# Where causal attention's q, k and v projections are computed: in the attention phase, or inside the scan before it

### What is the reference?

```python
# x: (4, 512, 512); T = 512 steps, B = 4 rows, D = 512
trace = scan(rk4_step, (cond, cond), drive=x)          # 512 steps, 4 stages each
# a stage: i_couple = tanh(q) @ coupling.T;  dq = q - q**3/3 - p + drive + i_couple + bias
qkv = einsum('bse,oe->bso', trace, Wqkv_w) + Wqkv_b    # 16 heads of 32
q, k = rotary(qkv[0]), rotary(qkv[1]);  v = qkv[2]
x = x + softmax(q @ k.T / sqrt(32) + causal_mask) @ v
x = x + ffn_sign(cond2(x, cond))                       # adaLN attention and FFN, then a sign-weight FFN
```

### What does the change do?

In the scan, the 12 tiles of Wqkv are loaded and turned behind the stages of steps 8 to 31, split by ScalarE and GpSimd into two float16 parts, and kept; the ada products move to steps 32 to 55. The trace is kept in another scale. For each chunk of 64 steps GpSimd splits the states into two float16 parts during the first 8 steps of the next chunk, and in 48 of that chunk's steps one product of 256 columns stands behind each stage of three steps in four: 12 groups of 12 products a chunk, taken by ScalarE at the fourth step. q and k, with bias and key scale, are stored twice, once with the halves of each head swapped; v is stored by token. The last chunk is split by VectorE and projected after the scan. The causal phase no longer projects: it loads q or k and its swapped copy, rotates and splits them, and loads and splits v. Projection, swap matmuls and splitting of the trace are gone from it.

```diff
-ADA_AT, ADA_PER, ADA_SLOTS = 16, 3, 4
+ADA_AT, ADA_PER, ADA_SLOTS = 32, 3, 4
+TURN_AT, CHUNK, SPLIT_STEPS, GROUPS0 = 8, 64, 8, 12
...
 # scan, sync: per chunk, and at the end for the last chunk
+            def store_qk(c, g):
+                at = slice(c * CHUNK, (c + 1) * CHUNK)
+                of = u_out[:, 2 * g:2 * g + 2, :].rearrange("p e (b t) -> p (e b) t", b=B)
+                sp.dma_start(u_dram[:, 2 * g * B:(2 * g + 2) * B, at], of).then_inc(s_u, 16)
+                for i in range(8):
+                    to = 16 * (i ^ 1)
+                    sp.dma_start(swapped_dram[to:to + 16, 2 * g * B:(2 * g + 2) * B, at], of[16 * i:16 * i + 16]).then_inc(s_u, 16)
...
-            sp.dma_start(trace_dram, trace[:, :, :, 1:T + 1]).then_inc(s_out, 16)
+            sp.wait_ge(s_u, 16 * STORES * CHUNKS)
...
 # scan, scalar
+            def take_qk(m, bank):
+                act.activation(u_out[:, m % C * 2 + m // C, :], bank[:, 0:B * CHUNK], ACT.Identity, bias=qk_bias[:, m:m + 1],
+                               scale=UNSCALE if m < C else UNSCALE * KEY_SCALE).then_inc(s_free, 1)
...
 # scan, tensor
+            def turn(m, c):
...
+                last = pe.matmul(fill_bank[:, c * P:(c + 1) * P], rows[:, m % 4, c * P:(c + 1) * P], identity[:, :],
+                                 is_transpose=True, start=(c == 0), stop=(c == C - 1), skip_group_check=True)
...
+            def qk_product(x, bank, m):
+                k, (a, b) = x // 3, PRODUCTS[x % 3]
+                return pe.matmul(bank[:, 0:B * CHUNK], wq[:, a, k, m], states[:, b, k, :], start=(x == 0), stop=(x == 11))
...
+                    if behind is not None:
+                        behind(s)
...
+            for j in range(GROUPS0):
...
+                for x in range(12):
+                    if j == 0 and x % 3 == 0:
+                        pe.wait_ge(s_tail, x // 3 + 1)
+                    if j < 2 * C:
+                        m = j // 2 + j % 2 * C
+                        last = qk_product(x, banks[j % 4], slice(m * P, (m + 1) * P))
+                    else:
+                        pair = (j - 2 * C) // 2
+                        last = v_product(x, banks[j % 4], slice(pair * P, (pair + 1) * P), j % 2)
+                last.then_inc(s_group, 1)
...
 # scan, gpsimd
+                if part == 0:
...
+                    g.tensor_copy(high, of).then_inc(s_hi, 1)
+                else:
+                    g.wait_ge(s_hi, C * (c - 1) + k + 1)
+                    g.tensor_tensor(low, of, high, ALU.subtract).then_inc(s_split, 1)
...
 # causal, sync
-                sp.dma_start(tr[:, c % 2, :], trace_dram[:, c, row, :]).then_inc(s_tr[c % 2], 16)
+                sp.dma_start(u[:, at, :], u_dram[:, t.n % (2 * M0) * B + t.row, :]).then_inc(s_u[at], 16)
+                sp.dma_start(swapped[:, at, :], swapped_dram[:, t.n % (2 * M0) * B + t.row, :]).then_inc(s_swapped[at], 16)
...
 # causal, tensor
-                if ahead:
-                    project(ahead)
...
 # causal, vector
-                v.tensor_tensor(turn_b[:, :], proj_bank[:, :], sin[:, :], ALU.mult).then_inc(s_tb, 1)
+                v.tensor_tensor(turn_b[:, :], swapped[:, t.n % SLOTS, :], sin[:, :], ALU.mult).then_inc(s_tb, 1)
```

More of the change, by code:

```diff
@@ L135, in scan_phase @@
         s_ada_w = [sem(f"s_ada_w{i}") for i in range(ADA_SLOTS)]
+        s_wq = [sem(f"s_wq{i}") for i in range(4)]
+        s_qk_bias, s_key, s_turned, s_free, s_whi, s_wlo = [sem("s_" + n) for n in ("qk_bias", "key", "turned", "free", "whi", "wlo")]
+        s_hi, s_split, s_tail, s_group, s_u = [sem("s_" + n) for n in ("hi", "split", "tail", "group", "u_out")]
         block = ctx.enter_context(nc.Block())
@@ L139, in scan_phase, with chunk_of @@
         PAIRS = B * TT // 2
+        WT = 3 * D // P
+        UNSCALE = 1.0 / (STATE_SCALE * TURN_SCALE)
+        FREE_TURNS = 2 * WT
+        STORES = 9 * C + 4
+        def chunk_of(t):
+            c, at = t // CHUNK, t % CHUNK - SPLIT_STEPS
+            return c, at // 4 if c >= 1 and 0 <= at < 4 * GROUPS0 else None, at % 4
         @block.sync
@@ L149, in _, with load_weights, load_ada @@
             sp.dma_start(x_dram, xT[:, :, :, :]).then_inc(s_x_out, 16)
-            with nc.allow_non_contiguous_dma(reason="3072 bias values, once"):
+            w_tiles = io["L0_attn_Wqkv_w"].rearrange("(m p) k -> m p k", p=P)
+            def load_weights(m):
+                if m >= 4:
+                    sp.wait_ge(s_turned, m - 3)
+                sp.dma_start(rows[:, m % 4, :], w_tiles[m]).then_inc(s_wq[m % 4], 16)
+            sp.wait_ge(s_tr, C + 2 * PAIRS)
+            for m in range(4):
+                load_weights(m)
+            with nc.allow_non_contiguous_dma(reason="bias values, once"):
+                sp.dma_start(qk_bias[:, :], io["L0_attn_Wqkv_b"][0:2 * D].rearrange("(m p) -> p m", p=P)).then_inc(s_qk_bias, 16)
                 sp.dma_start(ada_bias[:, :], io["L0_cond2_ada_b"].rearrange("(m p) -> p m", p=P)).then_inc(s_ada_bias, 16)
             ada_w_view = io["L0_cond2_ada_w"].rearrange("(c p) n -> p c n", p=P)
-            sp.wait_ge(s_x_out, 16)
-            sp.wait_ge(s_drive, 2 * PAIRS)
-            for e in range(ADA // ADA_PER):
+            def load_ada(e):
                 if e >= ADA_SLOTS:
@@ L159, in _, with store_v @@
                 sp.dma_start(ada_w[e % ADA_SLOTS], ada_w_view[:, :, e * ADA_PER * P:(e + 1) * ADA_PER * P]).then_inc(s_ada_w[e % ADA_SLOTS], 16)
-            sp.wait_ge(s_ada_done, ADA)
-            sp.dma_start(ada_dram, ada[:, :, :]).then_inc(s_out, 16)
-            sp.wait_ge(s_trace, 1)
-            sp.dma_start(trace_dram, trace[:, :, :, 1:T + 1]).then_inc(s_out, 16)
-            sp.wait_ge(s_out, 32)
+            sp.wait_ge(s_x_out, 16)
+            sp.wait_ge(s_drive, 2 * PAIRS)
+            for e in range(ADA_SLOTS):
+                load_ada(e)
+            for m in range(4, WT):
+                load_weights(m)
+            for e in range(ADA_SLOTS, ADA // ADA_PER):
+                load_ada(e)
+            def store_qk(c, g):
[5 more added lines that the diff above has]
+                    sp.dma_start(swapped_dram[to:to + 16, 2 * g * B:(2 * g + 2) * B, at], of[16 * i:16 * i + 16]).then_inc(s_u, 16)
+            def store_v(c, pair):
+                for b in range(2):
+                    sp.dma_start(v_dram[2 * pair + b, c * CHUNK:(c + 1) * CHUNK, :], v_out[CHUNK * b:CHUNK * b + CHUNK, pair, :]).then_inc(s_u, 16)
+            for c in range(CHUNKS - 1):
+                sp.wait_ge(s_free, FREE_TURNS + GROUPS0 * (c + 1))
+                for g in range(C):
+                    store_qk(c, g)
+                for pair in range(2):
+                    store_v(c, pair)
+                if c == 0:
+                    sp.wait_ge(s_ada_done, ADA)
+                    sp.dma_start(ada_dram, ada[:, :, :]).then_inc(s_out, 16)
+            done = FREE_TURNS + GROUPS0 * (CHUNKS - 1)
+            for g in range(C):
+                sp.wait_ge(s_free, done + 2 * g + 2)
+                store_qk(CHUNKS - 1, g)
+            for pair in range(2):
+                sp.wait_ge(s_free, done + 2 * C + 2 * pair + 2)
+                store_v(CHUNKS - 1, pair)
+            sp.wait_ge(s_out, 16)
+            sp.wait_ge(s_u, 16 * STORES * CHUNKS)
         @block.scalar
@@ L182, in _, with one_step @@
                 last.then_inc(s_drive, 1)
-            def one_step(t):
+            def one_step(t, behind=None):
                 for s in range(STAGES):
@@ new lines, in take_qk, with take_v, take @@
+            def take_qk(m, bank):
+                act.activation(u_out[:, m % C * 2 + m // C, :], bank[:, 0:B * CHUNK], ACT.Identity, bias=qk_bias[:, m:m + 1],
+                               scale=UNSCALE if m < C else UNSCALE * KEY_SCALE).then_inc(s_free, 1)
+            def take_v(pair, n, bank):
+                act.activation(v_out[:, pair, n * 2 * P:(n + 1) * 2 * P], bank[:, 0:2 * P], ACT.Copy, scale=UNSCALE).then_inc(s_free, 1)
+            def take(c, g):
+                act.wait_ge(s_group, GROUPS0 * (c - 1) + g + 1)
+                if g == 0 and c >= 2:
+                    act.wait_ge(s_u, 16 * STORES * (c - 1))
+                if g < 2 * C:
+                    take_qk(g, fill_bank)
+                else:
+                    take_v((g - 2 * C) // 2, g % 2, fill_bank)
@@ new lines, in _ @@
+            act.wait_ge(s_w, 2)
+            for t in range(T):
+                m, odd = (t - TURN_AT) // 2, (t - TURN_AT) % 2
+                if 0 <= m < WT and odd:
+                    one_step(t, lambda s: turned(m, s))
+                else:
+                    one_step(t)
+                if t == TURN_AT + 2 * WT:
+                    act.wait_ge(s_qk_bias, 16)
+                    act.activation(qk_bias[:, C:2 * C], qk_bias[:, C:2 * C], ACT.Copy, scale=KEY_SCALE).then_inc(s_key, 1)
+                    act.wait_ge(s_key, 1)
+                c, g, at = chunk_of(t)
+                if g is not None and at == 3:
+                    take(c, g)
```

(216 more changed lines are left out.)

232 lines of the change are left out of this document (83 added, 149 removed).

### Where does the old version spend its time?

One profiled execution on the slowest core, in us unless ns is written; L12 is line 12 of the kernel. 1 busy time (PEld: TensorE's weight loads), 2 busy tenths in 40 slices (PEclk: granted clock), 3 DMA queues, 4 the chain that ended last, 5 costly groups with the idle time before them and its releaser, 6 DMA issues. The chain is left out here.

```text
span 5364.0 us, 212516 instructions
## 1 busy us (share of the span) xinstructions
PE 4388.8 (82%) x78665; PEld 3796.1 (71%) x78665; DVE 4175.1 (78%) x25454; ACT 2309.8 (43%) x10538; POOL 1661.5 (31%) x5965
## 2 busy tenths in 40 slices
PE   6977777777777777777776888799999999879899
PEld 5966666666666666666665666587777787668787
DVE  8999999999999999999995667677777777621123
ACT  3343333333333333333333566455555555432243
POOL 2444444444444444444443221223232232100000
PEclk5555555555555555555557999899999999889999
DMA  2000000000000000000002000322222222040121
GB/s 95 27 1 1 1 1 1 1 1 1 1 1 1 1 1 1 1 1 1 1 1 84 30 21 17 99 67 72 82 92 79 74 79 71 28 157 32 60 82 40
DMA packets 147685, 188.32 MB, mean 35 GB/s; under 512 B 9148, under 2 KB 79364, under 8 KB 147112
## 3 DMA queue, kind: packets, MB, share of 16 engines
q1 hardware_dynamic: 145712, 182.66, 10.3%
q0 software_dynamic: 624, 0.75, 0.1%
q10 hardware_dynamic: 904, 0.15, 0.0%
HBM read 143.66 MB, written 39.90 MB: 34 GB/s over the span
## 5 line engine op out<-in xcount | busy, mean ns | idle before, releaser
L249 PE MATMUL bank<-tanh_parts,w_lo 128*128 128x4 f16 x32768 | 1209.8, 169 | 666.9 <-ACT tanh_parts L189 666.9
L249 PEld LDWEIGHTS bank<-tanh_parts,w_lo 128*128 128x128 f16 x32768 | 1036.5, 105 | 842.4 <-ACT tanh_parts L189 841.7
L189 ACT ACTIVATE tanh_parts<-ys 128x8 f16<-128x8 f32 x4096 | 858.1, 209 | 1713.8 <-DVE ys L347 1713.8
L257 PE MATMUL bank<-tanh_parts,w_hi 128*128 128x8 f16 x32768 | 1173.1, 173 | 3.0 <-issue 3.0
L257 PEld LDWEIGHTS bank<-tanh_parts,w_hi 128*128 128x128 f16 x32768 | 1032.3, 104 | 3.0 <-issue 3.0
L347 DVE TENSOR_TENSOR_SCAN ys<-mix,bank 128x24 f32<-128x24 f32 x4096 | 825.1, 204 | 71.2 <-PE bank L257 3.3
L190 ACT ACTIVATE tanh_full<-ys 128x8 f32<-128x8 f32 x4096 | 803.6, 196 | 0.0
L337 DVE TENSOR_TENSOR tanh_parts<-tanh_full,tanh_parts 128x8 f16<-128x8 f32 x4096 | 658.7, 167 | 1.9 <-ACT tanh_full L190 1.9
L1247 POOL TENSOR_TENSOR t_w_qk<-t_raw_qk,t_w_qk 128x512 fp32r<-128x512 f32 x128 | 168.1, 1336 | 710.2 <-ACT t_w_qk L1411 710.2
L516 PE MATMUL t_bank<-t_x,t_w_qk 128*128 128x512 f32 x1536 | 361.0, 391 | 12.8 <-DVE t_x L1667 12.8
L516 PEld LDWEIGHTS t_bank<-t_x,t_w_qk 128*128 128x128 f32 x1536 | 289.7, 189 | 73.9 <-DVE t_x L1667 13.5
(11 more groups left out here) (232 smaller groups left out, 9181.9 us busy)
## 6 DMA issues: line engine op xcount, KB each, us to landing
t_raw_qk<-L_cond_qkv_w_dram SPq DMA_DIRECT2D x128, 256.0 KB, 3.3
t_raw_vo<-L_cond_qkv_w_dram SPq DMA_DIRECT2D x16, 1024.0 KB, 5.1
t_raw_vo<-L_cond_out_w_dram SPq DMA_DIRECT2D x16, 1024.0 KB, 5.3
n<-t_parts SPq DMA_DIRECT2D x14, 1024.0 KB, 6.6
g_raw<-L_cond_ffn_w_dram SPq DMA_DIRECT2D x8, 1024.0 KB, 10.1
g_x<-n SPq DMA_DIRECT2D x8, 1024.0 KB, 11.6
xT<-L_cond_ada_w_dram SPq DMA_DIRECT2D x8, 768.0 KB, 5.5
t_x<-n SPq DMA_DIRECT2D x6, 1024.0 KB, 7.1
```

The source lines that it names most:

```text
L189: act.activation(tanh_parts[:, u, at, :, 0], ys[:, s, at, :, 2], ACT.Tanh, scale=1.0 / SCALE).then_inc(s_th, 1)
L249: pe.matmul(sums[:, :, 2], w_lo[:, w_of, k, m * P:(m + 1) * P], tanh_parts[:, u, k, :, 0], start=(m % 2 == 0 and k == 0), stop=False, skip ...
L257: last = pe.matmul(sums[:, :, 1:3], w_hi[:, w_of, k, m * P:(m + 1) * P], tanh_parts[:, u, k], start=False, stop=(m % 2 == 1 and k == C - 1 ...
```

### How fast was the old version?

| | |
|---|---|
| time, median of 3 (lowest to highest) | 5361.04 us (5359.41 to 5362.16) |
| the profiled execution: own time, span | 5365.56 us, 5364.0 us |
| busy share of the span: PE, DVE, ACT, POOL | 82%, 78%, 43%, 31% |
| PE idle before the low products of a stage (L249) | 666.9 us over 2,048 stages, 0.33 us each |
| last work of the scan; first scores of the causal phase | 2841.9 us; 2911.4 us |

### What was predicted before the run?

The scan was taken as set by VectorE, busy 115.6 of 120 us. Scan +10, stretch to the first scores -25 and attention rounds -105 summed to -120 us, giving 5241 us, within 5185 to 5295 us.

### What happened to the run time?

Faster: a run takes 1.2% less time than it did.

The changed kernel takes 5295.94 us (5295.09 to 5296.68, four runs) against 5361.19 us: a ratio of 0.9879, with a 95% interval from 0.9861 to 0.9896, or 65 us less. 120 us less was forecast; the time lies 1 us above the range that was given. The profiled execution took 5296.68 us, with a span of 5294.9 us.

What follows compares the result with a forecast made beforehand.

Steps and rivals of the forecast that it cites:

- a product of 256 columns fits into TensorE's idle time behind a stage: Scan: 1,008 products of 256 columns go into TensorE's 0.33 us idle gap before each stage's first products, nearly free.
- GpSimd's splits are nearly free: Scan: the gap also takes the GpSimd splits nearly free; about +10 us together with turns and loop entries.
- the loop entries cost next to nothing: Scan: loop entries share the about +10 us with the turns and the splits.
- the forecast 10 us: Scan: about +10 us in all for the turns, the splits and the loop entries.
- the stretch between the scan and the first scores falls from 70 to 45 us: Between scan and first scores: about 30 us for products and stores, 15 for loads and rotation; -25 us.
- the rounds lose 105 us: Attention: 39 rounds fall from 9.7 to 6.9 us each without projections, about -105 us.
- The 0.5 us added to the 6.4: Attention rounds: rotation and the split of v on VectorE and ScalarE add perhaps 0.5 us to 6.4 us a round.
- the clock might rise in the scan: Scan, way to still faster: added columns lift TensorE's clock from 0.50, bounded to about 70 us; no separate chance given.
- each product might delay its stage by 0.2 us: Scan, strongest way to slower: 256 columns don't fit the gap, 200 us more, about 5435 us; slower given 0.08.

### Why was the prediction right in the rounds and wrong in the scan?

The kernel became faster because the attention's rounds, without the projections, lost 117.7 us. It became 65 us faster and not 120, because the scan, forecast to grow by 10 us for all the new work in it, grew by 67. The main cause of that is two side costs of the new work: GpSimd's split operations hold up VectorE, and a loop of TensorE's fetches its code again. With the split operations of GpSimd replaced by memsets that read nothing, the kernel took 5262.76 us, and with TensorE's loop for v written out 5270.35 us, against 5295.94 us; with both it took 5234.64 us, where the scan was within 4.5 us of its old length.

**That a product of 256 columns fits into TensorE's idle time behind a stage** was right. In the steps with products the step stays at 5.45 us; the sum of all extra there is 0.1 us. It was argued from the ada products, which already filled the same gap at no cost, and that is the right kind of evidence: the same engine, the same place, a piece of work at least as long (49.9 us busy over 88 stages, 0.57 us each, against 0.37 us for a product of 256 columns).

**That GpSimd's splits are nearly free** is the step that failed, with the larger price: 38.6 us by the steps that were longer, 33 us by the run without the splits. GpSimd was busy only a third of the span, and its chain does stay in time, so by waits alone nothing should have been lost. But its 80 operations of 256 elements hold up VectorE, the engine that sets the scan. While one of them ran for 0.66 us, a VectorE operation of 16 elements with two inputs in SBUF (`known`) took 0.69 us instead of about 0.16, and the step became 0.58 us longer (0.30 for a copy of 0.40 us). Memsets of 0.74 us in the same places cost 0.05 us a step: it is not how long GpSimd works, but that it reads SBUF. That VectorE must need two operands from there, the rounds of the kernel before show. VectorE's `u_lo`, with two inputs in SBUF, took 0.68 us while GpSimd was idle and 1.42 us beside GpSimd's `qk_lo`, which reads SBUF; `val_lo`, an instruction of the same kind as `known` but with one of its inputs from TensorE's result in PSUM, took 0.68 us beside the same operation:

```profile
2994.10 0.68 DVE L938 TENSOR_TENSOR u_lo<-u,u_hi 128x512 fp32r<-128x512 f32 x1
...
3002.12 1.27 POOL L700 TENSOR_TENSOR qk_lo<-turned,qk_hi 128x512 fp32r<-128x512 f32 x1
3002.52 1.42 DVE L938 TENSOR_TENSOR u_lo<-u,u_hi 128x512 fp32r<-128x512 f32 x1
...
3010.72 1.27 POOL L700 TENSOR_TENSOR qk_lo<-turned,qk_hi 128x512 fp32r<-128x512 f32 x1 [3.09 <-ACT qk_hi L883]
3011.42 0.68 DVE L948 SCALAR_TENSOR_TENSOR val_lo<-m_proj,val_hi 128x512 f16<-128x512 f32 x1
```

So the trace before did hold the warning, in another phase; in the steady steps of the scan, where GpSimd's operations are all of 16 elements and about 0.22 us, there was none. The Trainium skill, in its page "SBUF — State Buffer", section "Who interferes with whom", says just this: a VectorE instruction with two SBUF inputs contends with a GpSimd instruction that reads SBUF, not with one that only writes it. The traces and the memset run agree. The Trainium skill's same section calls the ports that the two engines share an exclusive lock. The traces agree: `known` ended 0.03 us behind GpSimd's operation, and where `u_lo` began 0.06 us ahead of GpSimd (at 2898.66 us in the kernel before), it kept its 0.69 us and GpSimd's operation took 1.78 us instead of 1.3.

**That the loop entries cost next to nothing** (they shared the forecast 10 us with the splits and the turned weights) was wrong by 27.7 us. Not entries cost, but one jump back: TensorE's loop over eight steps found its first instructions gone and waited 2.9 to 6.6 us in each of seven chunks. The same products in loops over four steps gave 5266.67 us, and written out 5270.35 us, both without the wait. A body of eight steps holds 2,096 matmuls and weight loads of TensorE, one of four steps 1,048; a first pass over the eight brought 8 or 9 instruction blocks, and each second pass 10 or 11 more. The Trainium skill's page "Runtime: NRT & Kernel Launch", section "Instruction fetch mechanics", gives TensorE an instruction memory of 128 KiB, or 2048 instructions, and says that a taken branch to a target outside the current window of two pages waits for a load; the two bodies lie on the two sides of 2048. The Trainium skill's same section also says that the memory is only two lines of 16 KiB; by that the loops over four steps would have waited at every jump too, and here they did not (at most 0.18 us). That it is this size which decides is so an inference; the runs tried four and eight steps and nothing between.

**That the stretch between the scan and the first scores falls from 70 to 45 us** was right in kind: it fell to 53.6. Up to the first load of the next phase it took 30.8 us, where 30 was forecast, set by the queue of 40 small stores (21 us) rather than by the products (18 us). Behind it 23 us passed and not 15, since nothing was rotated until the loads and constants had landed after 10 us, and two rotations of some 6 us each came after that. What shorter stores or earlier loads would give wasn't tried.

**That the rounds lose 105 us** was right: they lost 117.7 us. (The forecast was 39 rounds at 2.8 us less each, which is 109 and not 105.) The stretch of the kernel before behind its last projection, 6.4 us a round, forecast the rest well: 333 us for 48 rounds and their drain is 6.9 us a round, although the granted clock there fell from 0.94 to 0.85. The 0.5 us added to the 6.4 for rotation and the split of v was a guess that no run tests, so that the 6.9 fits so closely is in part luck.

**That the clock might rise in the scan** did not happen: from 480 to 640 us, with products, it is 0.50, the lower level of 1.2 GHz, as in the kernel before. (The 70 us that this was bounded to don't follow from VectorE's idle time either: 4.5 of 120 us is 104 us over the scan.) **That each product might delay its stage by 0.2 us** did not happen either. (With 200 us more, the sum of the forecast gives 5441 us for that case, not 5435.)

### What carries over to other kernels?

Idle time of an engine is a place for new work only after asking what else the work touches: a GpSimd operation that reads SBUF beside a VectorE that is busy 96% of the time can be paid for at nearly its full length (0.58 of 0.66 us here, 0.30 of 0.40 for a copy), however idle GpSimd is. If such a pair already runs side by side in another phase of the old kernel, its trace shows the price: compare the same operation alone and beside the other engine. When a loop on one engine is unrolled further, look at the instruction queue of the profile: no blocks in the steady state mean that the body is held (one in 160 us here, and at most 0.18 us of wait at a jump), a block every few microseconds means that the jump back may have to wait (2.9 to 6.6 us here). And when a stretch of the old kernel already does what the new one will do, as the ada products and the last nine rounds did, its rate is worth more than a sum of durations: both of these readings held here.

### What did the runs show of the hardware that was not expected?

GpSimd memsets of 768 float16 elements, 0.74 us each, ran beside VectorE at a cost of 0.05 us, where a GpSimd subtraction of 0.66 us cost 0.58 us. In the other direction, a GpSimd operation of 1.3 us took 1.78 us where VectorE's operation with two inputs in SBUF had begun just before it. TensorE's jump back over eight steps waited about 3 us in the first five chunks, but 5.9 and 6.6 us in the last two; why these were longer wasn't tried.
